# An order of units for each engine, and one for SyncE's transfers, at the end of an attention phase

### What does this kernel compute?

```python
x = x + _L0_attn_ref(_layernorm(x), W_Q, W_K, W_V, W_O)   # 16 heads, 8 key/value heads, rope, softmax
x = x + _L0_ffn_ref(_layernorm(x), ...)
# _L0_ffn_ref, X of 2048 rows:
scores = _sigmoid(X @ gate_w.T)                    # 8 experts
_, idx = jax.lax.top_k(scores + router_bias, 2)
w = the two scores, normalised to a sum of 1
y_e = (silu(X @ W1[e]) * (X @ W3[e])) @ W2[e]      # 176 hidden columns for each expert
out = sum over the two experts of w * y_e  +  shared(X)   # shared: 352 hidden columns
```

### What does the change do?

Each computing engine gets a drain order of its own. The four hold the same units, but for letters that do nothing on an engine, and 18 slots in place of 14. TensorE does A1 ahead of s0, all of batch 5's shared expert ahead of A6, A13 and A14 ahead of u1, and slots 0 to 3 ahead of W0; VectorE does X ahead of w0, Y behind slot 5 and Z behind slot 10; GpSimd scatters batch 5 ahead of w0. SyncE gets one list for the rest of the phase: I a load of row numbers, B a write of finished rows, s, u, S `mid_out` of batches 5, 6, 7 and w, W `rows_out` of batches 6, 7. The down product of tile i goes to `bC[(i + 1) % 2]`, so tile 0's goes to the second half, and tile 1's waits for the tail of the last batch. TensorE's wait for the low halves moves from G to the first slot.

```diff
-IDS_AT, AHEAD = 12, 3
-DRAIN = "AsAtAtAsAtsAssAsAwAsAwXAwAuAuAuAu" + "GTuTuTuYWMWMMWMSMSMSSMSMSZSMMMMMM"
+AHEAD = 3
+DRAIN = {
+    "tensor": "AAsAtAsAAtsstsssAAwAwAAAwAuAAuTMTuuTMuMuMWMWuWMMSMSMSSMSSMSMMMMMMM",
+    "scalar": "wAtsAtsAAAssstAwAAATAAAswsAuWAAuMWTuuuMTMMuMWMuMSMSMSSMMMMSMSSMMMM",
+    "vector": "AAAsAtstsAAAsstAsXwwwsuTuMTuuMTuMuMWWMAWMAYuMSMSMASASSMSMAZMSMMMMMMAA",
+    "gpsimd": "sssAsAAstAtssuuwAAuAGAAMwAuuAMuwAMMWMAWutSMSMSMWMMSSMSSMMAMMTAMMTTM",
+}
+DRAIN_SYNC = "IIIIIwIIIBsBIIIWBIIIuIBIBIBSBIIIBIBIIBIBIBBIBIBIIIBBIIIBBBIBBIBBIIBBIBBIBBBBBBBBBBB"
...
-        def phase_a(*streams):
+        def phase_a(drain_order, *streams):
...
-            for c in DRAIN:
+            for c in drain_order:
                 next(drain[c])
...
+            def next_ids(i):
+                k = next(k for k in range(3) if i < TABLE_FROM[k + 1])
+                if i in TABLE_FROM:
+                    sp.wait_ge(m_tab, k + 1)
+                    for n in range(2):
+                        sp.wait_ge(scat[n], 16 * TOPK * NT * len(range(n, BATCHES - 2 + k, 2)))
+                load_ids(i)
+
+            ids, back = itertools.count(), itertools.count()
+            for c in DRAIN_SYNC:
+                if c == "I":
+                    next_ids(next(ids))
+                elif c == "B":
+                    rows_back(next(back))
+                elif c in "suS":
+                    mid_out(BATCHES - 3 + "suS".index(c))
+                else:
+                    rows_out(BATCHES - 2 + "wW".index(c))
...
-                        take(bC[i % 2][:, 0:D], yt[i % 4][:, :], m_dn, i + 1, m_y)
+                        take(bC[(i + 1) % 2][:, 0:D], yt[i % 4][:, :], m_dn, i + 1, m_y)
...
             def ready():
-                pe.wait_ge(we_lo_r, E_PIECES)
                 yield
...
             def tiles():
                 offs = {}
+                pe.wait_ge(we_lo_r, E_PIECES)
...
-                        if i >= 2:
+                        if i == 1:
+                            pe.wait_ge(a_clo, BATCHES)
+                        elif i >= 2:
                             pe.wait_ge(m_y, i - 1)
...
-                        y = bC[i % 2][:, 0:D]
+                        y = bC[(i + 1) % 2][:, 0:D]
```

More of the change, by code:

```diff
@@ L456, in load_ids @@
                 sp.dma_start(tb_x[:, i:i + 1], id_d[bass.ds(tile_row(i), P), :]).then_inc(ix_in[i % 4], 16)
[L458 to L463, removed]
             def rows_back(i):
@@ L671, in _ @@
             slots = tiles()
-            phase_a(front, project, first, attend, tail, output, shared, table, ready, slots)
+            phase_a(DRAIN["gpsimd"], front, project, first, attend, tail, output, shared, table, ready, slots)
             phase_m(slots, prep)
@@ L895, in _ @@
             slots = tiles()
-            phase_a(front, project, first, attend, tail, output, shared, table, ready, slots)
+            phase_a(DRAIN["scalar"], front, project, first, attend, tail, output, shared, table, ready, slots)
             phase_m(slots, prep)
@@ L1253, in _ @@
             slots = tiles()
-            phase_a(front, project, first, attend, tail, output, shared, table, ready, slots)
+            phase_a(DRAIN["vector"], front, project, first, attend, tail, output, shared, table, ready, slots)
             phase_m(slots, prep)
@@ L1633, in _ @@
             slots = tiles()
-            phase_a(front, project, first, attend, tail, output, shared, table, ready, slots)
+            phase_a(DRAIN["tensor"], front, project, first, attend, tail, output, shared, table, ready, slots)
             phase_m(slots, prep)
```

### What does the profiler show before the change?

How to read it: one execution, slowest core, us unless ns; L and a number is a source line. 1 busy time by engine, 2 the same in 40 slices (tenths; PEclk the granted TensorE clock), 3 DMA queues, 4 the chain that set the end, 5 groups by cost and what they waited for, 6 DMA issues and landing times.

```text
span 678.4 us, 10481 instructions
## 1 busy us (share of the span) xinstructions
PE 523.6 (77%) x3562; PEld 421.3 (62%) x3562; DVE 421.7 (62%) x1057; ACT 278.2 (41%) x587; POOL 281.2 (41%) x385
## 2 busy tenths in 40 slices
PE   3556878888888889787759797896277888988866
PEld 2433555656475656555449796785266778877765
DVE  4542647767575767575465656893457778777643
ACT  2416363645546373634414355653032334333222
POOL 3454251626464463601252636521675544523200
PEclk9566869999998999999889899999578999999988
DMA  8600000100101010101053345333411101100000
GB/s 294 261 16 17 1 17 16 48 17 9 56 1 48 1 48 1 34 16 32 17 189 92 58 131 168 109 94 134 135 43 31 34 14 49 47 15 17 1 16 31
DMA packets 31636, 40.09 MB, mean 59 GB/s; under 512 B 9664, under 2 KB 27584, under 8 KB 30688
## 3 DMA queue, kind: packets, MB, share of 16 engines
q1 hardware_dynamic: 26304, 25.83, 11.4%
q0 software_dynamic: 4432, 9.33, 5.7%
q10 hardware_dynamic: 848, 4.26, 1.7%
HBM read 27.25 MB, written 12.03 MB: 58 GB/s over the span
## 4 chain that ended last, share of the span: by engine, by line
PE 50%; DVE 19%; ACT 9%; DMA 7%; issue 4%; SPq 2%; POOL 2%; ACTq 1%; another core or an unknown queue 0%; DVEq 0%; POOLq 0%
PE bank_s L1351 4%; PE bank_c L1454 4%; PE bank_c L1435 3%; DVE nmx L1041 3%; PE bank_p L1351 3%; PE bank_s L1485 3%; PE bank_p L1355 3%; DMA tb_x<-row_ids 3%; ACT pT L813 2%; PE bank_g L1355 2%; PE bank_p L1357 2%; PE bank_p L1356 2%; PE bank_g L1357 2%; PE bank_g L1356 2%; DMA xt<-h_rows,tb_x 2%
## 5 line engine op out<-in xcount | busy, mean ns | idle before, releaser
L813 ACT ACTIVATE pT<-bank_s 128x512 f32<-128x512 f32 x128 | 69.4, 595 | 40.8 <-PE bank_s L1485 40.2
L1041 DVE TENSOR_REDUCE nmx<-bank_c 128x2 f32<-128x512 f32 x75 | 51.6, 688 | 34.9 <-PE bank_c L1454 32.7
L641 POOL DMA_INDIRECT xt<-h_rows,tb_x x39 | 37.5, 962 | 40.9 <-PE bank_s L1351 28.5
L538 POOL TENSOR_TENSOR rt<-raw,rope_sb 128x384 f32<-128x384 f32 x14 | 14.0, 1003 | 94.5 <-ACT raw L750 74.5
L1454 PE MATMUL bank_c<-kT,qT 64*128 64x256 f32 x150 | 39.0, 342 | 15.3 <-DVE nmx L1041 14.8
L1454 PEld LDWEIGHTS bank_c<-kT,qT 64*128 64x128 f32 x150 | 23.4, 195 | 37.5 <-DVE nmx L1041 30.3
L1485 PE MATMUL bank_s<-qT,kT 64*128 64x512 f32 x128 | 38.5, 528 | 8.5 <-ACT pT L813 4.6
L681 POOL DMA_INDIRECT yg<-y_rows,row x32 | 31.3, 979 | 26.9 <-DMA y_rows<-yt 18.3
L1355 PE MATMUL bank_p<-we_hi,mh_hi 128*128 x78 | 30.3, 389 | 14.4 <-DVE mh_lo L963 14.1
L1041 DVE TENSOR_REDUCE nmx<-bank_s 128x2 f32<-128x512 f32 x53 | 34.5, 684 | 9.4 <-PE bank_s L1454 5.7
L963 DVE TENSOR_TENSOR mh_lo<-bank_s,mh_hi 128x512 fp32r<-128x512 f32 (+1 forms) x42 | 27.2, 648 | 19.9 <-ACT mh_hi L738 19.8
(11 more groups left out here) (297 smaller groups left out, 1785.1 us busy)
## 6 DMA issues: line engine op xcount, KB each, us to landing
y_rows<-yt SPq DMA_DIRECT2D x39, 128.0 KB, 1.8
we_raw<-in_w_e SPq DMA_DIRECT2D x4, 1216.0 KB, 13.3
xL<-in_x SPq DMA_DIRECT2D x8, 256.0 KB, 2.9
xW<-in_x SPq DMA_DIRECT2D x8, 256.0 KB, 2.8
h_rows<-hB SPq DMA_DIRECT2D x8, 256.0 KB
x_mid<-xW SPq DMA_DIRECT2D x8, 256.0 KB, 2.2
xB<-x_mid SPq DMA_DIRECT2D x8, 256.0 KB, 4.3
out_y<-xB SPq DMA_DIRECT2D x8, 256.0 KB, 2.1
```

What stands on the lines that cost most here:

```text
L641: ops.indirect_dma_start(xt[i % 4][:, :], None, h_d[:, :], bass.IndirectOffsetOnAxis(ap=tb_x[:, i:i + 1], axis=0)).then_inc(m_in[i % 4], 16)
L813: ops.activation(probs(a, h, tc), bS[h], ACT.Exp).then_inc(a_exp, 1)
L1041: ops.tensor_reduce(dst, first_bank(b, u).rearrange("p (st n) -> p st n", st=NT), AX.X, ALU.max, negate=True).then_inc(a_max, 1)
```

### How fast was the old version?

| | us |
|---|---|
| median of 3 runs | 682.48 |
| lowest and highest | 677.15, 682.58 |
| profiled execution | 680.26 |
| its span, first to last instruction | 678.4 |
| TensorE busy in it | 523.6 |
| VectorE, GpSimd, ScalarE busy | 421.7, 281.2, 278.2 |

### What happened to the run time?

Change in run time: -0.74%.

The changed kernel takes **674.91 us** (median of 10 runs, 672.68 to 676.61), the kernel before 681.83 in the runs beside it (10 runs, 674.1 to 684.57). The ratio is **0.9926**, 95% interval 0.9897 to 0.9956: 5.0 us less (3.0 to 7.0). The forecast was 672.5 in a range of 662 to 680. The sign and most of the mechanism hold; the gain is smaller than the 7.7 us of the sum, and by the ratio it stays within the 1% that I had called "same".

A forecast was written before the change was run, and what follows sets the result against it. TensorE's work sets the end, so reordering recovers only its idle time and slow clock. 3.1 (to slot 15) + 5.1 (SyncE's block) - 0.5 (preparation) = 7.7 us off 680.26 gives 672.5 us, range 662 to 680.

The forecast's parts named there:

- The front: Drain until batch 7's output product: that product ends at 345.6, not 349.04, with slots 0 to 3 done.
- The added wait: Batch 7's x load waits behind the first B: TensorE idle 10.3 us, 347.7 to 358.0, then 1.9 of slow clock.
- The slow clock: TensorE runs slower after a stall of some 4 us or more: 1.9 us charged behind the x-load wait.
- The rival in which queues are loaded: SyncE's transfers behind B take 8.6 us, not 2.1 and 2.8: 12.4 us slower, 692.5; chance 0.07.
- Slots to 16: From batch 7's shared up product to slot 15: 3.4 + 6.5 - 5.8 - 1.0 = 3.1 us ahead.
- The id chain: Tile 8's row numbers wait for the second B: 9.5 us against 8.4, costed at nothing, bounds 0 and 10.
- The bank: First down product in bank_c's other half: the swap, and its wait at slot 5, cost and save nothing.
- The rest of the tiles: Tiles behind the drain: 5.1 us gained without SyncE's id block, minus 0.5 (bounded by 2.4) for the later preparation.
- My own sign of failure: Slot 22 to 23 still over 4 us would mean the preparation, not SyncE, held it.
- Given back: Id chain at its upper landings, or x load late: 6 us more, 678.5; chance 0.14.
- More comes back: Slow clock not paid, and 3.4 us of idle behind 390 also goes: 6.6 us more gained, 666; chance 0.18.
- all idle time: TensorE's 24.8 us of idle up to 390 and the 5.1 behind all go: 650; chance 0.04.

The follow-up runs named there:

- experiment 1: Changed kernel with s (write of batch 5's x, load of batch 7's) moved from behind the first B to the front of SyncE's list: 665.45 us, ratio 0.977.
- experiment 4: Changed kernel with the bank swap undone (tile i's down product in half i % 2 of bank_c, tail wait at tile 0): 675.53 us, ratio 0.9917.
- Experiment 10: Changed kernel with the preparation's two loads at ScalarE's slot 16 and VectorE's small row operations two steps later: 669.69 us, ratio 0.9835.
- experiment 2: New engine orders and bank with SyncE's earlier program (x load early, nine row-id loads in a block): 672.7 us, ratio 0.9871.
- experiment 3: Kernel before (its engine order and bank) with SyncE's new list, s moved to the front: 680.61 us, ratio 0.9984.
- experiment 12: Changed kernel with x load first, three ids ahead of two row writes, preparation's loads at slot 16, preparation from slot 18, row operations late: 662.94 us, ratio 0.9714.
- experiment 6: Changed kernel with the x load first and the preparation's two loads at ScalarE's slot 16: 664.77 us, ratio 0.9768.
- experiment 7: Experiment 6's kernel with the preparation spread from slot 18 on instead of slot 21: 662.85 us, ratio 0.9759.
- experiment 8: Experiment 1's kernel with three row-id loads moved ahead of two writes of y rows in SyncE's list: 663.8 us, ratio 0.9761.
- experiment 11: Experiment 1's kernel with VectorE's small row operations of the preparation later: 666.62 us, ratio 0.9815.
- experiment 9: Changed kernel with VectorE's eight small row operations of the preparation two steps later: 674.38 us, ratio 0.9919.

### Why was the prediction right, and which term was not?

**The front: right.** TensorE was to stand idle from 347.7 to 358.0, 10.3 us; the transposes of hB stand at 357.52 behind 9.50 us of idle time. Ten slots were to be done at about 378; slot 10 begins at 379.44. The chain from B to the residual add went as priced: x_mid issued at 348.84, the load at 351.10, the add at 353.78 (forecast 354.15).

**The added wait: right, and the largest single cost of the change.** The forecast charged it 10.3 us and 1.9 of slow clock, 12.2; experiment 1 takes it away and gains 10.6, of which its trace has 7.7 by slot 16. The slow clock was priced too high: from the transposes of hB to slot 7 the changed kernel takes 8.20 us, experiment 1 7.19, so it cost some 1.0. The rival in which queues are loaded and the transfers take 8.6 us (692.5) didn't come: they took 2.2 and 2.7.

**Slots to 16: right, in part by luck.** 3.1 ahead forecast, 3.6 found, but the slow clock was priced 0.9 too high and the wait at slot 8 at nothing, and these nearly cancel. Z shows as a wait of 2.5 us for mh_lo, forecast 2.8. The id chain isn't free: slot 8 stands 1.25 us for its gathered rows, inside the bounds of 0 and 10 and near the end that I took; a wait at slot 8 was still one of my signs of being wrong, and it came.

**The bank: right.** Nothing, by experiment 4.

**The rest of the tiles: mis-sized.** The step said +5.1 for SyncE's block and -0.5 for the later preparation. The first half came: slot 22 to 23 is a plain 2.11 and no yt waits, 4.4 us less. The second half was too small: 4.75 are lost by slot 38, 1.9 of them the preparation's share of slots 19 to 22 in its new place, and 1.35 behind it. The net of the step is 0.2 us in the profiled pair where 4.6 was forecast, and this is all that the sum lacks in that pair: 3.6 + 0.2 = 3.9 from the start of the drain, and the 0.95 that differs before it.

The pair overstates the miss. Against experiment 4's trace, which is as good a trace of the change, the same step nets 3.2 us (slots 16 to 38 take 56.15 us there, 59.93 before; 217.35 behind slot 38, 216.8 before). By the medians the sum lacks 2.7 us (5.0 measured, 3.0 to 7.0), between the two.

What stood behind the -0.5 is two holes of the preparation that I had not priced. Before, the one was small, beside a stall, and the other was there but unnoticed:
- the load of t. VectorE's first sum waited only 0.17 us for it; then VectorE stood 3.5 us for ScalarE, which waited for SyncE's block. Now the load takes 8.3 us from issue to landing and not 6.2, VectorE comes to it some 0.6 us sooner behind its issue, and waits 2.86 us, with the splits of the next slots queued behind it (417.69 to 422.18, 4.49 for one slot);
- the meeting of VectorE's small operations with GpSimd's split. It was there before (1.87 us at 426.71). In the changed kernel's trace TensorE waits 1.89 us behind it and the clock falls; in experiment 4's the clock stays.

Experiment 10 shows that they are what is missing: without both, the 4.75 us are back and more, and the time falls by 6.2 us, clear of the changed kernel's interval. The load's rows among the DMA issues (KB, us to landing), first before, then after, and the stretch in which it lands, before and after (the column ahead of the last is the DMA share):

```profile
t<-in_tern ACTq DMA_DIRECT2D x1, 768.0 KB, 6.2
```
```profile
t<-in_tern ACTq DMA_DIRECT2D x1, 768.0 KB, 8.3
```
```profile
410.00:420.00 10.00, 6.18 (x45) 5.44 (x43) 6.25 (x12) 4.25 (x11) 8.73 (x10) 1.00 0.54 165
```
```profile
410.00:420.00 10.00, 6.92 (x50) 6.27 (x48) 5.32 (x16) 6.28 (x15) 6.87 (x9) 1.00 0.77 246
```

More is under way beside it (0.77 of the DMA engines' time against 0.54). Before, SyncE's block stood over the whole load (issued at 406.31, the block from 403.31 to 415.2) and with it the writes of finished rows stood back. Experiments 2 and 3 fit: the block is gone or ends ahead of the load's issue, and VectorE waits 2.4 and 2.0 us. The load's landing was not tried by itself, so that this is the reason is argued, not shown.

My own sign of failure, "slot 22 to 23 still over 4 us, in which case not SyncE but the preparation held it", looked at the right two suspects, but took them for alternatives. They were both there, and the stall of the one covered the wait for the other.

"Given back" (678.5) had the right idea at the wrong place: what gave back was the preparation, not the id chain. "More comes back" and "all idle time" asked for engines without holes; experiment 12 came to 662.9 only with the x load moved.

**Open**: how much of the 6.2 us of experiment 10 is the load and how much the meeting, since alone each moves the time by 1.2 and 0.5 us only; what lets the clock fall behind slot 23 in some traces and not in others; and why experiments 6, 7, 8 and 11, each with one more hole filled, can't be told from experiment 1. Single traces differ by nearly 3 us in the waits for gathered rows (1.7 and 4.5) and by 2.3 in slots 23 to 38 (43.59 and 41.33), as much as such a hole is worth.

### What carries over to other kernels?

When a stall of several us goes, look for what was waiting beneath it before counting it as gain: here SyncE's block stood over a load that landed just in time, and where the two no longer coincided the load was late. A transfer placed in a list behind something that is produced late is as late as that thing, so follow each load to its first reader; one letter in SyncE's list was worth 10.6 us, twice the gain of the whole change. And don't take one trace for the kernel: two traces of kernels that take the same time differed by 2.3 us in the very stretch in question, so a small term of a sum is settled by medians of many runs, with the trace to say where to look.

### What did the runs show of the hardware?

The meeting of VectorE and GpSimd is exact. In the changed kernel row_l runs from 428.09 to 430.02, and GpSimd's split, which ends at 429.97, is this row of its timeline:

```profile
428.68 1.29 POOL L672 TENSOR_TENSOR wb_lo<-wb_raw,wb_hi 128x512 fp32r<-128x512 f32 x1
```

In the kernel before, VectorE's long one ends at 428.58 (426.71 + 1.87) and GpSimd's split at 428.52:

```profile
427.24 1.28 POOL L668 TENSOR_TENSOR wb_lo<-wb_raw,wb_hi 128x512 fp32r<-128x512 f32 x1
```

In every trace with such a long operation (eight kernels besides these two) it ends 0.05 to 0.07 us after the fourth split of GpSimd, whichever of the eight was the long one; moved away from the splits, none is long (experiments 9 to 12). The Trainium skill, SBUF — State Buffer, section "Who interferes with whom", says that a VectorE instruction with two inputs in SBUF contends with a GpSimd instruction that reads SBUF, that the port pair they share is an exclusive lock, and that the order of issue decides who is blocked. The trace agrees that VectorE is held to the end of GpSimd's instruction (1.9 us for 0.19); who was issued first can't be read from it, since VectorE's row begins 0.5 to 0.6 us ahead of GpSimd's.
